# The expert layer of an adaLN kernel: eight steps of four batches, with the outputs added by indirect DMAs

**Profile.** How to read it: one execution, slowest core, us unless ns; L and a number is a source line. 1 busy time by engine, 2 the same in 40 slices (tenths; PEclk the granted TensorE clock), 3 DMA queues, 4 the chain that set the end, 5 groups by cost and what they waited for, 6 DMA issues and landing times.

```text
span 1017.1 us, 9490 instructions
## 1 busy us (share of the span) xinstructions
PE 737.3 (72%) x2687; PEld 403.6 (40%) x2687; DVE 687.5 (68%) x823; ACT 487.8 (48%) x891; POOL 492.7 (48%) x248
## 2 busy tenths in 40 slices
PE   3773666585577878787873877778786309999998
PEld 2342345431122323333320323323232309989887
DVE  6733587564897898989456978989986692133332
ACT  1413232376665565655565655646562203245554
POOL 6102664200798898989004998988884000000000
PEclk8765787596699999999965989989899557799999
DMA  3000000000000000000000000000003200000000
GB/s 145 1 0 3 1 1 1 0 0 1 0 0 1 0 0 0 0 0 0 0 1 0 0 1 0 1 0 0 0 0 125 82 0 2 1 11 2 10 10 10
DMA packets 4785, 10.44 MB, mean 10 GB/s; under 512 B 729, under 2 KB 2922, under 8 KB 4114
## 3 DMA queue, kind: packets, MB, share of 16 engines
q1 hardware_dynamic: 4722, 10.05, 2.6%
q0 software_dynamic: 32, 0.02, 0.0%
HBM read 7.97 MB, written 2.10 MB: 10 GB/s over the span
## 4 chain that ended last, share of the span: by engine, by line
PE 37%; DVE 27%; issue 14%; POOL 10%; ACT 9%; DVEq 1%; DMA 0%; ACTq 0%; POOLq 0%; SPq 0%
DVE hs_all L1329 6%; DVE ps L1316 6%; POOL hc_all L448 5%; PE ps L906 4%; PE ps L996 3%; PE ps L1030 3%; PE ps L1020 3%; PE ps L1012 3%; ACT ps L651 2%; POOL dbu L435 2%; PE ps L912 2%; DVE c_row L1272 2%; PE ps L811 1%; DVE big L1131 1%; POOL big L424 1%
## 5 line engine op out<-in xcount | busy, mean ns | idle before, releaser
L906 PE MATMUL ps<-hc_all,ident 128*128 128x512 f32 x512 | 267.0, 648 | 18.2 <-POOL hc_all L448 17.1
L448 POOL TENSOR_TENSOR hc_all<-hs_all,c_row 128x1024 f32<-128x1024 f32 x88 | 210.6, 2393 | 30.1 <-DVE hs_all L1329 28.8
L648 ACT COPY c_row<-ps 128x512 f32<-128x512 f32 x128 | 74.9, 585 | 174.9 <-PE ps L933 152.4
L906 PEld LDWEIGHTS ps<-hc_all,ident 128*128 128x128 f32 x512 | 103.3, 206 | 114.4 <-issue 74.5
L651 ACT ACTIVATE da<-big,a_neg 128x511 f32 (+1 forms) x176 | 117.2, 716 | 0.0
L1329 DVE TENSOR_TENSOR_SCAN hs_all<-da,ps 128x1024 f32<-128x1024 f32 x48 | 109.8, 2287 | 7.0 <-ACT da L651 1.1
L1316 DVE TENSOR_TENSOR ps<-big,ps 128x1024 f32<-128x1024 f32 x88 | 107.3, 1219 | 9.1 <-POOL big L424 4.8
L1329 DVE TENSOR_TENSOR_SCAN hs_all<-ps,dbu 128x1024 f32<-128x1024 f32 x40 | 91.2, 2280 | 24.6 <-ACT ps L651 12.8
L448 POOL TENSOR_TENSOR hc_all<-w_ffn,c_row 128x1024 f32<-128x1024 f32 x40 | 94.1, 2353 | 17.5 <-DVE w_ffn L1329 17.5
L435 POOL TENSOR_TENSOR dbu<-big,w_mod 128x1024 f32<-128x1024 f32 x40 | 96.1, 2402 | 0.0
L1329 DVE TENSOR_TENSOR_SCAN w_ffn<-da,ps 128x1024 f32<-128x1024 f32 x40 | 91.5, 2287 | 6.3 <-ACT da L651 1.1
(11 more groups left out here) (255 smaller groups left out, 1225.3 us busy)
## 6 DMA issues: line engine op xcount, KB each, us to landing
tmpA<-w_in SPq DMA_DIRECT2D x2, 1024.0 KB, 6.9
tmpB<-w_in SPq DMA_DIRECT2D x2, 1024.0 KB, 9.0
x_tok<-x_in SPq DMA_DIRECT2D x1, 1024.0 KB, 6.6
xn_rows<-xn SPq DMA_DIRECT2D x1, 1024.0 KB, 5.1
out<-x_tok SPq DMA_DIRECT2D x4, 256.0 KB, 2.1
w_mod<-w_mod_in SPq DMA_DIRECT2D x1, 768.0 KB, 4.5
w_ffn<-w_ffn_in SPq DMA_DIRECT2D x1, 560.0 KB, 7.3
w_in<-w_in_in SPq DMA_DIRECT2D x1, 512.0 KB
```

The lines of the kernel that those rows point to most:

```text
L448: nc.gpsimd.tensor_tensor(hc[:, n % 4, :, :], hs3[HS_BUF[n]].rearrange("p (i s) -> p i s", i=IC), c_row[:, n % 4, :].unsqueeze(1).to_broad ...
L648: nc.scalar.copy(c_row[:, n % 4, :], ps[:, CB, :]).then_inc(c_cs, 1)
L906: mm = nc.tensor.matmul(ps[:, YS + i, :], ident[:], hc[:, n % 4, i, :], start=(n == 0), stop=(n == NS - 1))
```

**Old kernel.**

- time, median of three runs: 1019.66 us (1012.16 to 1019.88)
- profiled execution: its own time, span: 1018.89 us, 1017.1 us
- busy: TensorE, VectorE, ScalarE, GpSimd: 737.3, 687.5, 487.8, 492.7 us
- top-score search on VectorE (start of the first round to the slots): 808.90 to 836.46 us
- expert steps on TensorE: 839.24 to 1013 us

**Task.**

```python
def _L1_ffn_ref(x, router_w, w1, b1, w2, b2):
    ...
    capacity = max(1, int(Sz * CAP_FACTOR / E) + 1)      # 512 * 2 / 8 + 1 = 129
    scores = softmax(einsum('bsd,ed->bse', x, router_w), axis=-1)
    gate_vals, sel_idx = top_k(swapaxes(scores, 1, 2), capacity)
    tokens = x[b_idx, sel_idx]
    h = einsum('becd,edh->bech', tokens, w1) + b1[None, :, None, :]
    h = gelu(h, approximate=False)
    y = einsum('bech,ehd->becd', h, w2) + b2[None, :, None, :]
    gated = y * gate_vals[..., None]
    return zeros_like(x).at[b_idx, sel_idx].add(gated)
...
h = layernorm(x) * (1 + cb) + sb
x = x + gb * _L1_ffn_ref(h, ...)
```

**Change tried.** The expert part goes over the experts alone, with four batches in one step. The tokens are cut into three bfloat16 parts and gathered by bfloat16 products with a one-hot matrix; a further narrow product gives each slot its row number and gate. The 129th tokens are two further columns in each half of the hidden product. `x_tok` is stored to the result as soon as the Mamba block is added, and each expert's gated outputs are added to it in device memory by indirect DMAs of GpSimd, four of 128 rows and one of 4 rows a step. Apart from that, in the Mamba block the C row of step 6 is broadcast ahead of the projection at step 5. The diff is cut to its core.

```diff
+        x_parts = big[:, 0:3 * T // 2].bitcast(BF16).rearrange("p (k t d) -> p k t d", k=3, t=NT)
+        GRP = 2 * P + 2
+        COL = [0, P, 2 * P + B, 3 * P + B]
+        gelu = big[:, 3072:3072 + 2 * HC * 2 * GRP].rearrange("p (k c n) -> p k c n", k=2, c=HC)
...
+        pick = da[:].rearrange("p k i s -> p (k i s)").bitcast(BF16).rearrange("p (k b t n) -> p k b t n", k=2, b=B, t=TB)
+        xg = hc_all[:, 0:4 * GRP].rearrange("p (k n) -> p k n", k=2)
+        yg = hc_all[:, 1088:1088 + 2 * B * D].rearrange("p (k b d) -> p k b d", k=2, b=B)
...
+            sp.wait_ge(c_out, L * B)
+            sp.dma_start(b2, b2_in).then_inc(ld_b2, 16)
+            sp.wait_ge(m_x, B)
+            sp.dma_start(out.rearrange("(t p) d -> p t d", p=P), x_tok[:]).then_inc(stored, 16)
+            sp.wait_ge(e_xs, B)
+            sp.dma_start(xm_rows.rearrange("(t p) d -> p t d", p=P), x_mod[:]).then_inc(st_rows, 16)
+            sp.wait_ge(added_last, 16 * E)
+            for b in range(B):
+                sp.wait_ge(added[b], 16 * E)
...
+            pool.wait_ge(e_hi, B)
+            pool.wait_ge(e_xs, B)
+            nc.gpsimd.tensor_tensor(x_rest, x_mod[:], x_parts[:, 0, :, :], ALU.subtract).then_inc(e_rest, 1)
+            pool.wait_ge(e_rest, 1)
+            pool.wait_ge(e_mid, 1)
+            nc.gpsimd.tensor_tensor(x_parts[:, 2, :, :], x_rest, x_parts[:, 1, :, :], ALU.subtract).then_inc(e_lo, 1)
...
             pool.wait_ge(e_last, 1)
             pool.wait_ge(st_rows, 16)
-            pool.wait_ge(consts, 10)
-            nc.gpsimd.indirect_dma_start(xl_rows, None, xn_rows, bass.IndirectOffsetOnAxis(last_row[:], 0)).then_inc(ld_last, 16)
+            nc.gpsimd.indirect_dma_start(xl_rows, None, xm_rows, bass.IndirectOffsetOnAxis(last_row[:], 0)).then_inc(ld_last, 16)
+            pool.wait_ge(stored, 16)
+            pool.wait_ge(l_list, 1)
+            for e in range(E):
+                pool.wait_ge(e_ylg, e + 1)
+                for b in range(B):
+                    after(pool, added[b], 16 * e)
+                nc.gpsimd.indirect_dma_start(out, bass.IndirectOffsetOnAxis(last_rows[:, e:e + 1], 0), ylg[:, e % 2, :], None,
+                                             compute_op=ALU.add).then_inc(added_last, 16)
+                pool.wait_ge(e_list, e + 1)
+                for b in range(B):
+                    pool.wait_ge(e_yg, B * e + b + 1)
+                    pool.wait_ge(added_last, 16 * (e + 1))
+                    nc.gpsimd.indirect_dma_start(out, bass.IndirectOffsetOnAxis(slot_row[:, e, b:b + 1], 0), yg[:, e % 2, b, :],
+                                                 None, compute_op=ALU.add).then_inc(added[b], 16)
...
+            for b in range(B):
+                act.wait_ge(e_xm, b + 1)
+                bank = ps[:, b, :].rearrange("p (t d) -> p t d", t=TB)
+                nc.scalar.copy(x_mod[:, b * TB:(b + 1) * TB, :], bank).then_inc(e_xs, 1)
+                nc.scalar.copy(x_parts[:, 0, b * TB:(b + 1) * TB, :], bank).then_inc(e_hi, 1)
...
+            def inputs(e):
+                act.wait_ge(e_gather, e + 1)
+                after(act, e_h, HC * (e - 1))
+                for g in range(2):
+                    ins = nc.scalar.copy(xg[:, e % 2, COL[2 * g]:COL[2 * g] + 2 * P], ps[:, XG, 2 * g * P:2 * (g + 1) * P])
+                ins.then_inc(e_xg, 1)
...
-            expert_gelu(B * E - 1, E - 1)
-            slot_outputs(B * E - 1, E - 1)
+                    at = HC * e + c
+                    act.wait_ge(e_h, at + 1)
+                    after(act, e_y, 2 * (e - 1))
+                    nc.scalar.activation(gelu[:, e % 2, c, :].rearrange("p (g n) -> p g n", g=2), ps[:, HH + 2 * (at % 2):HH + 2 * (at % 2) + 2, 0:GRP], ACT.Gelu,
+                                         bias=b1[:, at:at + 1]).then_inc(e_g, 1)
+                if e + 1 < E:
+                    inputs(e + 1)
...
+                def c_broadcast(b, n):
+                    if (n - 1) % NS + ROWS_AHEAD in SHARE:
+                        after(pe, c_bs, len(SHARE) * (l * B + b) + shares(n - 1 + ROWS_AHEAD) + 1)
+                    else:
+                        after(pe, c_cs, NS * (l * B + b) + n)
+                    nc.tensor.matmul(ps[:, CB, :], row_sel[:, NS + n, :], bc_parts[:, b, :], start=True,
+                                     stop=True).then_inc(c_cb, 1)
...
-                        if (n - 1) % NS + ROWS_AHEAD in SHARE:
-                            after(pe, c_bs, len(SHARE) * (l * B + b) + shares(n - 1 + ROWS_AHEAD) + 1)
-                        else:
-                            after(pe, c_cs, at)
-                        nc.tensor.matmul(ps[:, CB, :], row_sel[:, NS + n, :], bc_parts[:, b, :], start=True,
-                                         stop=True).then_inc(c_cb, 1)
+                        if n != OUT_AT + 1:
+                            c_broadcast(b, n)
...
                         if n == SKIP_AT:
                             add_skip(b)
+                        if n == OUT_AT:
+                            c_broadcast(b, n + 1)
                         if n == OUT_AT and not isinstance(b, int):
                             pe.wait_ge(c_y, l * B + b)
...
+            def gather(e):
+                after(pe, e_xg, e)
+                after(pe, e_list, e)
+                after(pe, e_yld, e - 1)
+                for b in range(B):
+                    at, n = B * e + b, b * E + e
+                    pe.wait_ge(e_pick, at + 1)
+                    for c in range(TB):
+                        for k in range(3):
+                            mm = nc.tensor.matmul(ps[:, XG, b * P:(b + 1) * P], x_parts[:, k, b * TB + c, :], pick[:, e % 2, b, c, :],
+                                                  start=(c == 0 and k == 0), stop=(c == TB - 1 and k == 2))
+                mm.then_inc(e_gather, 1)
+                for b in range(B):
+                    at, n = B * e + b, b * E + e
+                    for c in range(TB):
+                        mm = nc.tensor.matmul(ps[:, LIST, at * AUX:(at + 1) * AUX], pick[:, e % 2, b, c, :], aux[:, c, n, :],
+                                              start=(c == 0), stop=(c == TB - 1))
+                    mm.then_inc(e_at, 1)
...
-            def gather(b, at, e):
-                pe.wait_ge(e_pick, at + 1)
-                pe.wait_ge(e_batch, b + 1)
-                after(pe, e_xg, at)
-                for c in range(TB):
-                    mm = nc.tensor.matmul(ps[:, XG, 0:P], xn_b[:, c, :], pick[:, e % 2, c, :], start=(c == 0),
-                                          stop=(c == TB - 1))
-                mm.then_inc(e_gather, 1)
-            def rows(at, e):
-                after(pe, e_place, at)
-                nc.tensor.matmul(ps[:, SLOT, :], row_sel[0:BE, bass.ds(at, 1), :].rearrange("p r n -> p (r n)"), slot_rows,
-                                 start=True, stop=True)
-                nc.tensor.matmul(ps[:, GATE, :], row_sel[:, bass.ds(at, 1), :].rearrange("p r n -> p (r n)"), gate_parts,
-                                 start=True, stop=True).then_inc(e_rows, 1)
-            def hidden(at, e):
-                pe.wait_ge(e_xg, at + 1)
-                after(pe, e_g, at)
...
+            def hidden(e):
+                pe.wait_ge(e_xg, e + 1)
+                pe.wait_ge(e_xgl, e + 1)
                 for c in range(HC):
-                    mm = nc.tensor.matmul(ps[:, HH, c * P:(c + 1) * P], w1[:, e, c * P:(c + 1) * P], xg[:, e % 2, :],
-                                          start=True, stop=True)
-                mm.then_inc(e_h, 1)
-            def outputs(at, e):
-                pe.wait_ge(e_g, at + 1)
-                after(pe, e_ye, at)
+                    at = HC * e + c
+                    after(pe, e_g, at - 1)
+                    for g in range(2):
+                        mm = nc.tensor.matmul(ps[:, HH + 2 * (at % 2) + g, 0:GRP], w1[:, e, c * P:(c + 1) * P], xg[:, e % 2, g * GRP:(g + 1) * GRP],
+                                              start=True, stop=True)
+                    mm.then_inc(e_h, 1)
+            def outputs(e):
+                pe.wait_ge(e_g, HC * (e + 1))
+                pe.wait_ge(e_list, min(e + 2, E))
+                after(pe, e_yld, e)
                 for c in range(HC):
-                    mm = nc.tensor.matmul(ps[:, YY, 0:D], gelu[:, c, :], w2[:, e, c, :], start=(c == 0), stop=(c == HC - 1))
-                mm.then_inc(e_y, 1)
...
-            def scatter(b, at, e):
-                pe.wait_ge(e_ye, at + 1)
-                pe.wait_ge(e_place, at + 1)
-                if e == 0:
-                    after(pe, e_drain, b)
-                for j in range(TB):
-                    mm = nc.tensor.matmul(ps[:, ACC, j * P:(j + 1) * P], place[:, e % 2, j * P:(j + 1) * P],
-                                          y_slots[:, e % 2, :], start=(e == 0 and j == 0), stop=False)
-                mm.then_inc(e_scatter, 1)
...
+            pe.wait_ge(e_lo, 1)
+            pe.wait_ge(e_aux, 1)
```

(189 more changed lines are left out.)

157 lines of the change are left out of this document (26 added, 131 removed).

**Outcome.** Run time went down by 5.6%.

The changed kernel takes 959.35 us (median of four runs, 954.48 to 960.02), against 1017.0 for the kernel before in the same series (1012.16 to 1019.88): a ratio of 0.9437, 95% interval 0.9397 to 0.9477. The profiled execution took 958.83 us, its span is 957.1, so the two traces are 60.0 us apart.

A forecast was written before the change was run, and what follows sets the result against it. The prediction took TensorE to set the pace in the expert part, with the indirect additions level at 13 to 14 us a step. 1019.66 less 45 (expert part) and 10 (C row) gave 965 us, 8 times in 10 between 943 and 992.

The forecast's parts named there:

- eight steps of about 14 us, 113 in all: Expert part on TensorE: eight steps at 9.6 us of float32 products plus likely 4.5 of gather, 113 us where 173 were spent.
- the first gather gives back some 8 us: Start of the expert part: the first gather needs all four batches at the low clock, the projection waits; some 8 us lost.
- the end is VectorE's sums and the last additions, some 9 us: Kernel's end: instead of a plain store, VectorE's sums and the last indirect additions, costing some 9 us.
- The forecast's way to a slower kernel: Indirect additions: 128-row issues of 2.5 us and landings of 5 make a step 22 us, kernel about 1025; slower by over 1% 0.03.
- six places at 1.5 to 2 us, 10 us: Mamba block, step 6 of each batch: the scan no longer idles for a C row behind the projection; 10 us gained.
- the parts of x are cut while VectorE searches: Before the expert part: x is cut into parts while VectorE still searches the top scores; nothing counted for it.

**Why the time came out near the forecast, with terms that missed.**

**The main cause.** With eight steps of four batches in place of 32, and no scatter on TensorE, its time for the expert part fell from 174.0 to 102.5 us; of these 71.5 us the new end of the kernel, indirect additions still running when TensorE is done, takes 20.0 back (23.9 us behind TensorE's last product instead of 3.9). With the C row put back behind the projection the changed kernel took 966.52 us against 1019.6 for the kernel before, so the expert part alone is worth 53.1 of the 60.3 us; with the C row ahead it takes 959.35.

**What TensorE no longer does.** With 60 of the 64 narrow products of the 129th tokens left out, the kernel before took 993.95 us instead of 1019.6, and its expert products 24.1 us less: some 16.6 us of the products themselves, and 7.5 us beyond them. The granted clock then stood at 1.00 from 844 us on, where it had been 0.61 to 0.79 in most stretches until 892. By an estimate from these windows, the 30 us or so of other products that ran between 844 and 892 us at a mean clock of 0.77 lost 7 us by it. After the change those tokens are two more columns of a product that runs anyhow (4 of 516) and 1.03 us of output products a step. The rest, some 47 us, is close to what the scatter and the row products had cost. At full clock the two row products (L1003, L1005) took 0.54 us and four scatter products (L1030) 0.89, from start to start, and 32 times 1.43 is 45.8. This second piece is argued: no run left the scatter out alone, and the 8 us that the output products of the 129th tokens now cost are not split off.

```profile
1002.38 0.39 PE L1003 MATMUL ps<-hs_all,row_sel 32*128 32x512 bf16 x1
...
1002.92 1.06 PE L1012 MATMUL ps<-big,tmpA 128*128 128x128 f32 x8
1003.82 1.06 PE L1030 MATMUL ps<-big 128*128 128x128 f32 x8
1004.71 1.06 PE L996 MATMUL ps<-big 128*128 128x128 f32 x8
```

**Step "eight steps of about 14 us, 113 in all": too long by 17 us.** From the first hidden product to the last output TensorE took 96.0 us. Products were priced at 0.265 us by the recorded length of four, 1.06 us, but such records overlap: the next four start 0.89 us later (1003.82 and 1004.71 in the lines above). The hidden and output products of a step therefore took 8.5 us instead of 9.6. The gather took 3.1 us instead of 4.5: its 48 bfloat16 products of 128 columns ran 56 ns apart, with their weight loads beside them. The last step has no gather; the first gather, which was priced once more by itself, was among the eight.

**Step "the first gather gives back some 8 us": nearly right.** It took 6.5 us, from 830.68 to 837.14, at a granted clock of 0.50 first and 0.82 later.

**Step "the end is VectorE's sums and the last additions, some 9 us": too short by 11 us.** This is the step that failed: 20.0 us were given back there. A round of five indirect additions was reckoned at 13 to 14 us, level with a step of TensorE at 14, and then dropped from the sum. The round indeed took 13.0 to 14.0 us, but TensorE's step only 12.1 to 12.9, and its last one 9.4, without a gather. So the additions fell behind: the first one of a round was issued 1.0 us after its values were ready in the first round and 12.7 in the last. TensorE ended at 933.2 us, the kernel at 957.1. With the 4-row addition issued between the second and third 128-row one, and no addition waiting for another of the same expert, the kernel took 946.6 us, 12.8 less, with all its work. With one bfloat16 part in the gather instead of three TensorE ended 11.4 us earlier and the kernel took 956.15 us, only 3.2 less: TensorE did not set the end. The forecast's way to a slower kernel, a round of 22 us from issues of 2.5 us and landings of 5, did not come: an issue for 128 rows took 1.56 us, as for 32, and landing 3.4.

The two errors, 17 us one way and 11 the other, cancel in part, and they have one root: the additions kept nearly the pace of 14 us that the forecast had given to TensorE. From the first hidden product to the end the kernel took 120.0 us, near the forecast's 113 and 9, but with another engine as the limit. So the expert part, forecast at 45 us (its own terms, 173 less 113, 8 and 9, make 43), gave 53.1, and the total came near with two of its terms far off; that is in part luck.

**Step "six places at 1.5 to 2 us, 10 us": the mechanism right, the net gain 2.8 us smaller.** The step expected that the scan at step 6 of a batch no longer waits while the C row stands behind the projection. By the two times above the C row ahead is worth 7.2 us (959.35 against 966.52). In traces that are done with the first batch at the same instant, the two layers gained 4.6 and 4.7 us, 9.3 in all or 1.55 for each place. Then 2.1 us were lost again ahead of the first gather, where the router's products took 7.00 us at a granted clock of 0.50 in the changed kernel and 5.28 at 0.69 with the C row put back; the forecast had no term for this.

**Step "the parts of x are cut while VectorE searches": right.** The last part was ready at 815.9 us, the search ended at 825.3.

**What to carry to other kernels.**

When one engine's work shrinks, lay the period of every other chain in the loop beside the new period, not the old: a chain that looks level becomes the limit once that engine's step comes out shorter than reckoned, and its lag adds up to the end. In a ring of transfers count the landings that stand in a row, and order the transfers so that something else is issued in between; here moving one of five issues, and taking out the waits within an expert, gave 12.8 us. Price back-to-back products by their distance from start to start, and look at the granted clock beside a stretch of many narrow products before taking its pace as given.

**What the runs showed of the hardware.**

The views of the changed kernel's two lines that add to the result, first that of the 4-row additions, then that of the 128-row ones:

```profile
L510 POOL DMA_INDIRECT out<-hc_all,hs_all x8: 1332/1341/1397, 848.6 to 942.8; - x8
...
DMA to landing us min/median/max: 2.5/2.6/2.8
```

```profile
L516 POOL DMA_INDIRECT out<-hc_all,hs_all x32: 1541/1558/2079, 852.0 to 951.8; - x32
...
DMA to landing us min/median/max: 3.2/3.4/3.7
```

- An addition of 4 rows of 512 bytes landed 2.6 us after its issue, one of 128 rows 3.4: 32 times the bytes for 0.8 us. The Trainium skill, "DMA: Bandwidth & Descriptors", section "Anatomy of one DMA", puts a fixed part of about 2.0 us, most of it waiting for the write's receipt, ahead of a part that goes with the bytes; the trace agrees in that most of the landing does not go with the bytes, and both times are longer than that fixed part.
- GpSimd's issue of such an addition took 1.34 us for 4 rows and 1.56 for 128, and the issues went out 1.9 us apart when nothing else held them.
- The Trainium skill, "DMA: Bandwidth & Descriptors", section "Rules for kernel authors", has an accumulating DMA wait for the semaphore of an earlier one on the same bytes, since an addition that lands in between would be lost. All kernels here with such additions keep that wait between experts; no run here shows a loss. The slots and the 129th token of one expert are different rows, which is why the wait between those could go.
- With 64 products of 4 columns beside others the granted clock stood at 0.61 to 0.79 in most stretches of the kernel before, although TensorE was recorded as busy throughout (8.00 of 8.00 us at 0.61); with 60 of them left out it stood at 1.00 from 844 us on. 16 products of 6 columns a step left it at 1.00 in the kernel after. That the clock has two levels, 1.2 and 2.4 GHz, is in the Trainium skill, "TensorE: Matmul & The Clock Gate", section "What's actually happening"; the trace agrees, with 0.50 at the start of the expert part and 1.00 later, and means in between for stretches that hold both.
